# Masked attention with residual layer norm: the lead projections in the attention's bank, scores and maxima in turns, the normalise earlier, and the end in parts

## The diff under test

- A lead projection, that is a "prj" at the start of block 0 or 4, is written into the half bank of ot_ps that no attention uses at that time, not into a bank of the ring ("lead").
- In blocks whose number isn't a multiple of 4 the order is now score, maximum, score, maximum (it was maximum, score, score, maximum).
- The normalise of blocks 3 and 7 stands ahead of that block's scores and maxima, not behind them.
- Statistics, deviations, scaling and the adding of the bias of the batch before move to later blocks.
- In the prologue the weights of q and k come in two loads of half the columns, and ScalarE's second copy of a projection ("keep") is a step of its own.
- At the end GpSimd takes the sums of block 5, the second quarter of the output projection stands behind the last attention, and the second half of the rows is finished, scaled and stored in two parts.

```diff
@@ -27,26 +27,31 @@
-    begin = {0: {0: [("prj", (0, 2))], 4: [("prj", (1, 2))]}, 1: {0: [("prj", (3, 1))], 4: [("prj", (3, 2))]}}[pp]
+    lead = {0: {0: (0, 2), 4: (1, 2)}, 1: {0: (3, 1), 4: (3, 2)}}[pp]
     extra = {
-        0: {1: [("o", 0)], 2: [("v", 3)], 3: [("o", 1)], 5: [("o", 2), ("dev", 0)], 6: [("o", 3)], 7: [("prj", (2, 2)), ("conv", 0)]},
-        1: {0: [("scale", 0)], 1: [("prj", (0, 2)), ("dev", 1)], 2: [("prj", (1, 2)), ("scale", 2)], 3: [("prj", (2, 2)), ("conv", 1)],
+        0: {1: [("o", 0)], 2: [("v", 3)], 3: [("o", 1)], 5: [("o", 2)], 6: [("o", 3)], 7: [("prj", (2, 2)), ("dev", 0), ("conv", 0)]},
+        1: {1: [("prj", (0, 2))], 2: [("prj", (1, 2)), ("dev", 1), ("scale", 0)], 3: [("prj", (2, 2)), ("scale", 2), ("conv", 1)],
             4: [("scale", 4)], 5: [("v", 0), ("scale", 6)], 6: [("v", 1), ("conv", 2)], 7: [("v", 2), ("conv", 3)]},
     }[pp]
-    after = {0: {2: [("st", 0)], 4: [("st", 1), ("agg", 0)], 6: [("st", 2)], 7: [("st", 3), ("agg", 1)]}, 1: {}}[pp]
+    after = {0: {2: [("st", 0)], 5: [("st", 1)], 6: [("agg", 0)], 7: [("st", 2)]}, 1: {1: [("st", 3), ("agg", 1)]}}[pp]
     if first:
-        begin = {4: [("prj", (1, 2))]}
+        lead = {4: (1, 2)}
         extra = {0: [("v", 1), ("conv", 3)], 1: [("v", 2)], 2: [("v", 3)], 3: [("prj", (0, 2))], 7: [("prj", (2, 2)), ("conv", 0)]}
         after = {}
     blocks = []
     for n in range(8):
         order = []
         if n % 4 == 0:
-            order += [("mt", n // 4)] + begin.get(n, [])
-        order += [("max", (n, 0)), ("s", (n, 0)), ("s", (n, 1)), ("max", (n, 1))]
+            order.append(("mt", n // 4))
+        if n in lead:
+            order.append(("lead", lead[n]))
         if n % 4 == 3:
             order.append(("norm", 0 if n > 4 else 1))
+        row_steps = [("s", (n, 0)), ("max", (n, 0)), ("s", (n, 1)), ("max", (n, 1))]
+        order += row_steps if n % 4 else [row_steps[1], row_steps[0], row_steps[2], row_steps[3]]
         order += after.get(n, [])
         order += [("att", n - 1)] if n else [("att_before", 7)]
         if n % 4 == 1:
@@ -68,11 +73,17 @@
-PROLOGUE = [("prj", (0, 1)), ("conv", 0), ("prj", (1, 1)), ("max", (4, 0)), ("prj", (2, 1)), ("max", (4, 1)), ("max", (5, 0)),
-            ("conv", 1), ("prj", (3, 1)), ("max", (5, 1)), ("max", (6, 0)), ("prj", (0, 2)), ("max", (6, 1)), ("max", (7, 0)), ("prj", (1, 2)),
-            ("max", (7, 1)), ("prj", (2, 2)), ("conv", 2), ("prj", (3, 2)), ("v", 0)]
+PROLOGUE = [("prj", (0, 1)), ("keep", (0, 1)), ("prj", (1, 1)), ("conv", 0), ("keep", (1, 1)), ("max", (4, 0)), ("prj", (2, 1)), ("keep", (2, 1)),
+            ("max", (4, 1)), ("max", (5, 0)), ("conv", 1), ("prj", (3, 1)), ("keep", (3, 1)), ("max", (5, 1)), ("max", (6, 0)),
+            ("prj", (0, 2)), ("keep", (0, 2)), ("max", (6, 1)), ("max", (7, 0)), ("prj", (1, 2)), ("keep", (1, 2)), ("max", (7, 1)),
+            ("prj", (2, 2)), ("keep", (2, 2)), ("conv", 2), ("prj", (3, 2)), ("keep", (3, 2)), ("v", 0)]
 UNITS = ((0, 0), (1, 0), (1, 1), (0, 1))
+LEAD_HALF = ({(0, 2): 0, (1, 2): 1}, {(3, 1): 0, (3, 2): 1})
...
@@ -310,6 +321,8 @@
             load_xt(0, 1)
             load_adj(0, 1)
             load_adj(0, 2)
+            for n, late in enumerate(("wq2_in", "wk2_in")):
+                sp.dma_start(w_sb[n][:, :, P:D], w_v[n][:, :, P:D]).then_inc(S[late], 16)
             sp.dma_start(w_sb[2][:], w_v[2]).then_inc(w_in[2], 16)
...
-            for f in range(2):
-                store(B - 1, f)
-            for f in range(2):
-                sp.wait_ge(out_st[f], B * 16)
+            store(B - 1, 0)
+            for c in range(2):
+                sp.wait_ge(S["tail_done"], 2 * c + 2)
+                h = slice(T // 2 + 2 * c, T // 2 + 2 * c + 2)
+                sp.dma_start(out_v[B - 1][:, h], y[:, h]).then_inc(out_st[1], 16)
+            sp.wait_ge(out_st[0], B * 16)
+            sp.wait_ge(out_st[1], (B + 1) * 16)
...
@@ -360,6 +376,10 @@
                 pp, j, f = s % 2, 2 * (n % 4) + a, n // 4
                 if j == 0 and s > 0:
                     pe.wait_ge(S["n_done"], n_half(s - 1, f))
+                if j == 0:
+                    for kind, (k, ahead) in (step for step in blocks_of(s // 2, pp)[n] if step[0] == "lead"):
+                        if s + ahead < 2 * B:
+                            pe.wait_ge(S["prj_out"], n_prj(s + ahead, k))
...
+                        if kind in ("prj", "lead") and idx in ((0, 2), (2, 2)) and pp == 0:
+                            pe.wait_ge(xt_in[idx[0] // 2], b * 16 + 32)
+                        if kind == "lead":
+                            f = LEAD_HALF[pp][idx]
+                            if s > 0:
+                                pe.wait_ge(S["n_done"], n_half(s - 1, f))
+                            project((pp + idx[1]) % 2, idx[0], ot_ps[:, f])
                         if kind not in BANKS_OF:
                             continue
-                        if kind == "prj" and idx in ((0, 2), (2, 2)) and pp == 0:
-                            pe.wait_ge(xt_in[idx[0] // 2], b * 16 + 32)
                         if kind == "o":
                             pe.wait_ge(S["n_done"], n_half(s - 1, idx // 2))
                         banks = take(kind, idx, b, pp)
...
-                if kind == "conv":
+                if kind in ("conv", "keep"):
                     continue
                 banks = take(kind, idx, -1, 1)
                 if kind == "prj":
                     if idx == (1, 1):
                         pe.wait_ge(S["wk_in"], 16)
+                    if idx in ((0, 2), (1, 2)):
+                        pe.wait_ge(S[("wq2_in", "wk2_in")[idx[0]]], 16)
...
             end = 2 * B - 1
             pe.wait_ge(S["n_done"], n_half(end, 0))
-            for c in range(2):
-                bank, = take("o", c, B, 0)
-                output(c, bank)
+            bank, = take("o", 0, B, 0)
+            output(0, bank)
             banks = [take("l", 1, B, 0)[0], take("l", 1, B, 0)[0]]
             attend_tile(end, T - 1, 0)
             pe.wait_ge(S["sum_done"], n_sum(end, T - 2))
@@ -512,9 +538,10 @@
                                             start=False, stop=True)
                 last.then_inc(S["l_full"], 1)
             attend_tile(end, T - 1, 1).then_inc(S["pv_done"], 1)
-            for c in range(2, 4):
+            for c in range(1, 4):
                 bank, = take("o", c, B, 0)
-                pe.wait_ge(S["half_done"], 2 * (c - 1))
+                if c > 1:
+                    pe.wait_ge(S["half_done"], 2 * (c - 1))
                 output(c, bank)
...
-            def finish(tiles):
+            def finish(tiles, count):
                 def link(n):
-                    dve.wait_ge(S["y_tail"], n)
+                    dve.wait_ge(S["y_tail"], count * 4 + n)
                 v, r, t = var[:, tiles], near[:, tiles], newton_t[:, tiles]
-                dve.wait_ge(S["near_done"], 4 * B)
+                nc.vector.tensor_scalar(v, mv[:, tiles, 1], EPS, None, ALU.add).then_inc(S["y_tail"], 1)
+                dve.wait_ge(S["near_done"], 4 * B + 2 * count)
                 nc.vector.tensor_tensor(out=t, in0=r, in1=r, op=ALU.mult).then_inc(S["y_tail"], 1)
-                nc.vector.tensor_scalar(v, mv[:, tiles, 1], EPS, None, ALU.add).then_inc(S["y_tail"], 1)
                 link(2)
-                nc.vector.tensor_tensor(out=t, in0=t, in1=v, op=ALU.mult).then_inc(S["y_tail"], 1)
+                nc.vector.scalar_tensor_tensor(out=t, in0=t, scalar=-0.5, in1=v, op0=ALU.mult, op1=ALU.mult).then_inc(S["y_tail"], 1)
                 link(3)
-                nc.vector.tensor_scalar(t, t, -0.5, 1.5, ALU.mult, ALU.add).then_inc(S["y_tail"], 1)
+                nc.vector.scalar_tensor_tensor(out=rstd[:, tiles], in0=t, scalar=1.5, in1=r, op0=ALU.add, op1=ALU.mult).then_inc(S["y_tail"], 1)
                 link(4)
-                nc.vector.tensor_tensor(out=rstd[:, tiles], in0=t, in1=r, op=ALU.mult).then_inc(S["y_tail"], 1)
-                link(5)
             def scale(tiles):
                 for t in range(T)[tiles]:
                     nc.vector.tensor_scalar(y[:, t, :], y[:, t, :], mv[:, t, 0:1], rstd[:, t:t + 1],
-                                            ALU.subtract, ALU.mult).then_inc(S["y_done"], 1)
...
-                            if last and pp == 1 and idx[0] >= 6 and idx[1] == 1:
-                                sum_block(idx[0] - 1)
+                            if last and pp == 1 and idx == (7, 1):
+                                sum_block(6)
...
-            early, late = slice(0, T // 2), slice(T // 2, T)
-            out_banks = [ring.take("o", c, B, 0)[0][0] for c in range(2)]
+            out_banks = [ring.take("o", 0, B, 0)[0][0]]
             sum_banks = [ring.take("l", 1, B, 0)[0][0] for c in range(2)]
-            for c in range(2):
-                residual(B - 1, c, out_banks[c])
-                statistics(B - 1, c)
-            aggregate(B - 1, early)
```

(75 more changed lines are left out.)

## The program it belongs to

```python
# x: (8, 1024, 256) f32, adj: (8, 1024, 1024) bool, four heads of 64
q, k, v = split_heads(x @ Wq), split_heads(x @ Wk), split_heads(x @ Wv)
sim = jnp.einsum('bhid,bhjd->bhij', q, k) * 64 ** -0.5
sim = jnp.where(adj[:, None], sim, -jnp.finfo(sim.dtype).max)
attn = jax.nn.softmax(sim, axis=-1)
out = jnp.einsum('bhij,bhjd->bhid', attn, v)        # back to (8, 1024, 256)
y = x + out @ Wo + bo
return (y - mean(y)) / sqrt(var(y) + 1e-5)          # over the last axis
```

## The kernel as it stood

| | |
|---|---|
| device time, median of 3 runs | 905.89 us (905.4 to 907.14) |
| the profiled execution: its time, its span | 907.27 us, 905.0 us |
| granted TensorE clock, mean | 0.989 |
| busy: PE, DVE, ACT, POOL | 859.1, 756.7, 532.4, 769.5 us |
| busy share: PE, DVE, ACT, POOL | 95%, 84%, 59%, 85% |
| DMA | 44.11 MB, mean 49 GB/s |
| by engine, the chain that ended last | PE 73%, DVE 11%, ACT 9%, POOL 3%, issue 3%, DMA 1% |

### One profiled run, no edit

The page is one execution under the profiler, slowest core; times in us unless marked ns, Lnnn a source line. Parts: engine busy times, 40 slices in busy tenths (PEclk is TensorE's granted clock), DMA queues, the critical chain, the costliest instruction groups (busy, mean ns, idle before and its releaser), DMA issues.

```text
span 905.0 us, 15603 instructions
## 1 busy us (share of the span) xinstructions
PE 859.1 (95%) x5414; PEld 436.2 (48%) x5414; DVE 756.7 (84%) x1845; ACT 532.4 (59%) x893; POOL 769.5 (85%) x510
## 2 busy tenths in 40 slices
PE   8999999999999999999999999999999999999965
PEld 3544455545554455444554445554455444544423
DVE  4788878988888878987888977988888988899864
ACT  4656574467645776467754677547764477644541
POOL 3569998889998898988998989988999889998771
PEclk9999999999999999999999999999999999999988
DMA  5101130001400113001310014000140002100111
GB/s 191 60 24 36 36 93 24 2 13 59 140 25 1 36 59 117 25 12 47 108 48 21 13 59 140 25 1 12 59 140 24 1 13 83 59 1 1 47 47 46
DMA packets 39980, 44.11 MB, mean 49 GB/s; under 512 B 1888, under 2 KB 35808, under 8 KB 39904
## 3 DMA queue, kind: packets, MB, share of 16 engines
q1 hardware_dynamic: 39360, 42.61, 14.7%
q10 hardware_dynamic: 544, 0.52, 0.2%
HBM read 34.73 MB, written 8.39 MB: 48 GB/s over the span
## 4 chain that ended last, share of the span: by engine, by line
PE 73%; DVE 11%; ACT 9%; POOL 3%; issue 3%; DMA 1%; SPq 0%; DVEq 0%; POOLq 0%; ACTq 0%
PE ot_ps L368 22%; PE ps L350 15%; PE ps L401 9%; PE ps L385 8%; PE ps L426 6%; PE ps L410 5%; PE ps L356 5%; DVE ps L547 5%; ACT mask_n L694 4%; DVE ps L530 3%; PE ps L418 3%; POOL psums L849 3%; ACT plain L719 2%; ACT staged L716 1%; DVE psums L538 1%
## 5 line engine op out<-in xcount | busy, mean ns | idle before, releaser
L849 POOL TENSOR_TENSOR psums<-psums,probs 128x1024 f32<-128x1024 f32 x186 | 442.6, 2379 | 22.0 <-ACT probs L703 3.9
L703 ACT ACTIVATE probs<-ps 128x512 f32<-128x512 f32 x512 | 294.8, 598 | 238.2 <-DVE ps L530 213.8
L547 DVE CUSTOM_DVE_ANT_0 ps<-ps,mask_n 128x512 f32<-128x512 f32 x512 | 343.0, 714 | 93.5 <-PE ps L385 93.5
L530 DVE SCALAR_TENSOR_TENSOR ps<-mask_t,ps 128x512 f32<-128x512 uint8 x512 | 323.8, 698 | 10.0 <-PE ps L356 8.9
L368 PE MATMUL ot_ps<-probs,v_sb 128*64 128x512 f32 x1024 | 248.6, 606 | 0.0
L350 PE MATMUL ps<-staged 64*128 64x512 f32 x1536 | 229.3, 401 | 13.3 <-ACT plain L719 10.7
L350 PEld LDWEIGHTS ps<-staged 64*128 64x128 f32 x1536 | 146.4, 186 | 56.1 <-issue 25.7
L385 PE MATMUL ps<-staged 64*128 64x512 f32 x512 | 121.1, 462 | 8.3 <-DVE mx L547 6.1
L368 PEld LDWEIGHTS ot_ps<-probs,v_sb 128*64 128x64 f32 x1024 | 62.4, 136 | 110.6 <-issue 98.2
L356 PE MATMUL ps<-mrow,sel 64*128 64x512 f32 x512 | 105.8, 397 | 0.6 <-DVE mrow L562 0.6
L385 PEld LDWEIGHTS ps<-staged 64*128 64x128 f32 x512 | 51.6, 184 | 112.7 <-issue 55.0
(11 more groups left out here) (69 smaller groups left out, 610.6 us busy)
## 6 DMA issues: line engine op xcount, KB each, us to landing
adj_u<-in_adj_dram SPq DMA_DIRECT2D x32, 256.0 KB, 3.6
mask_t<-in_adjt_dram SPq DMA_DIRECT2D x32, 256.0 KB, 4.0
y<-in_x_dram SPq DMA_DIRECT2D x16, 512.0 KB, 3.8
out_dram<-y SPq DMA_DIRECT2D x16, 512.0 KB, 2.9
xt_sb<-in_xt_dram SPq DMA_DIRECT2D x15, 512.0 KB, 3.7
xt_sb<-in_xt_dram SPq DMA_DIRECT2D x2, 256.0 KB, 3.7
wq<-in_wq_dram ACTq DMA_DIRECT2D x1, 256.0 KB, 3.8
wk<-in_wk_dram ACTq DMA_DIRECT2D x1, 256.0 KB, 6.0
```

The source lines that it names most:

```text
L530: nc.vector.scalar_tensor_tensor(out=banks[h][:], in0=mask_t[:, j, f * HALF:(f + 1) * HALF], scalar=-1.0, in1=banks[h][:], op0=ALU.add, op ...
L547: nc.vector.tensor_tensor_reduce(out=banks[h][:], in0=banks[h][:], in1=mask_n[:, i, a * HALF:(a + 1) * HALF], scale=1.0, scalar=-3.0e38, o ...
L703: nc.scalar.activation(probs[n % RING][:, h, a], banks[h][:], ACT.Exp, scale=SCALE * BIG).then_inc(S["p_ready"], 1)
L849: nc.gpsimd.tensor_tensor(out=psums[:, :, f], in0=psums[:, :, f], in1=both[:, :, a], op=ALU.add).then_inc(S["sum_done"], 1)
```

## Timing with the edit

The edit cost 7.8% of the run time.

The changed kernel takes 976.58 us (975.26 to 976.91); the kernel before took 906.05 us in the same comparison. The ratio is 1.0776, with a 95% interval of 1.0763 to 1.079. The profiled execution took a span of 974.5 us against 905.0 us.

What follows compares the result with a forecast made beforehand. TensorE was taken as the limit, busy 107.44 of 110 us, so gains come from its waits or the two ends: 8 + 1 + 7 + 1 = 17 us, giving 889 us, range 882 to 898.

Steps and rivals of the forecast that it cites:

- this risk: In 128 blocks, the new order makes a score wait 0.2 us for a bank: 26 us, about 915 us; slower 0.06.
- the turns: Order of scores and maxima: may cut TensorE's 6.1 us of waits for VectorE's maxima; 1 us with halved weight loads.
- The lead projections: In the body, scores no longer wait for ScalarE's copy of a projection: 8 of 10.7 us gained.
- The start: Holds some of TensorE's 6.1 us of waits for maxima; 1 us counted for halved weight loads and the new order.
- The end: Last row sums end near 883.5 instead of 890.5, 7 us, and storing by parts gives 1 more.
- the earlier normalise: At the end, normalise comes ahead of the last masks, not behind four VectorE sums; last row sums 7 us earlier.
- storing in parts: At the end of the kernel, storing by parts gives 1 us more.
- VectorE's last two additions: At the end, VectorE's last two sums need 2.5 to 5.5 us, while GpSimd takes two at about 2.4 each.

## Afterwards

### Why the prediction was wrong

**The main cause.** The prediction was 889 us, faster, and the kernel took 976.6 us against 906.1. The whole loss comes from the new order of scores and maxima in a block (a score is masked by VectorE and goes through ScalarE's exponential, a maximum is reduced by VectorE). With the old order put back and all else of the change kept, the kernel took 896.9 us; with the new order alone put into the kernel before, it took 1004.5 us. TensorE's results stand in a ring of six PSUM banks, three pairs, and a block has four steps that take a pair, so the fourth step needs the pair of an earlier step of the same block. In the old order (maximum, score, score, maximum) TensorE computes two scores before it comes back to the first pair, and VectorE has reduced that pair by then. In the new order (score, maximum, score, maximum) it has one maximum and one score to do, and the pair must first be masked by VectorE and then read by ScalarE's exponential. So TensorE waited 84.3 us in 93 waits, one in every block with the new order, 0.91 us on average; with the old order the fourth step waits 5.5 us in all.

**The step that failed.** The prediction named this risk and priced it at 0.2 us for each of 128 blocks, 26 us in all and about 915 us, and gave a slower kernel a chance of 0.06. This term is the one that failed. The prediction did not ask which bank the fourth step gets; it was that step, the second maximum, that waited, and not a score. The profile before held what the answer needs, in these rows of one of its blocks:

```profile
529.20 0.96 PE L350 MATMUL ps<-staged 64*128 64x512 f32 x6
529.65 2.52 DVE L530 SCALAR_TENSOR_TENSOR ps<-mask_t,ps 128x512 f32<-128x512 uint8 x4
...
530.21 0.42 PE L385 MATMUL ps<-staged 64*128 64x512 f32 x2
530.50 2.30 ACT L703 ACTIVATE probs<-ps 128x512 f32<-128x512 f32 x4 [0.48 <-POOL psums L849]
```

A mask takes about 0.63 us (four in 2.52) and an exponential about 0.6, so two masks and the last exponential behind them need about 1.9 us from the first mask to the release, while a score and a maximum (529.20 to 530.63) take TensorE 1.3 to 1.4 us. In the changed kernel 0.2 us before the first mask and 0.15 behind the last exponential came on top. The wait was 0.91 us on average, 4.5 times the price, and it came in each of the 93 blocks. TensorE sets the pace here, at 107.4 busy us of 110 in the kernel before, so its waits go into the time: from the kernel without the turns to the one with them all of its waits together grew from 28.3 to 98.2 us and its busy time from 856.4 to 866.4, which is the 80 us between the two. The prediction counted the turns, together with weights loaded in halves at the start, as a gain of 1 us.

**What holds the bank is the queue, not one engine.** My first reading, that the exponential is too late a reader, was too narrow. Giving the second maximum the pair of the first maximum, with the turns kept, took the exponential out of the wait and made the kernel slower still, 1079.4 us with 149.6 us of waits, since on VectorE the masks of the first score stand ahead of that maximum. Turns that begin with a maximum took 953.7 us with 51.6 us of waits. Issuing the attention of the block before, 1.94 us of work, ahead of the fourth step left 0.2 us of the wait and took 917.8 us, with the turns and the banks unchanged. So the turns cost as much as they do because TensorE has too little to do before the fourth step. The 21 us that remain between 917.8 and 896.9 are no waits, which are 22.5 against 28.3 us in all; TensorE's busy time is 28 us longer for the same matmuls, and why is for the most part not shown. The Trainium skill ("Perfetto Trace Analysis", section "Optimization Strategy") says that consistent bubbles, the same gap repeating on the engine that should be saturated, can mean that there isn't enough PSUM for the next tile. The trace agrees, with 93 gaps of 0.91 us on average, and adds that with the same six banks the order of the steps alone makes or removes them.

**The lead projections: about as forecast, though not run alone.** They were to give 8 of the 10.7 us that scores waited for the copy of a projection out of its bank. That wait is gone, and with the old order kept the stretch from the first score to the last row sums over a whole half of the queries fell from 836.1 us (28.0 to 864.1) to 828.7 us (26.6 to 855.3), by 7.4 us, all that was moved in the body taken together; 9.4 us of waits for exponentials, 1.2 us before, took part of it back.

**The start: the number right, one reason misread.** With the old order kept, the first score moved from 28.0 to 26.6 us, by 1.4 us, where the start and the turns were to give 1; which part of the new start gave it was not run alone. The turns have no share in it. The prediction placed some of the 6.1 us that TensorE waits for VectorE's maxima in the start, but these are seven waits of fourth steps between 165 and 812 us, and 5.5 us of such waits stayed with the old order.

**The end: mis-sized.** It was to give 7 us by the earlier normalise and 1 by storing in parts. From those row sums to the end it took 40.9 us before and 39.2 us with the old order kept, a gain of 1.7 us: the final row sums, of quarters, ended 2.8 us earlier (23.6 us after those and not 26.4), and the stretch behind them, where storing in parts was to help, was 1.1 us longer (15.6 against 14.5). The normalise did come earlier, 7.0 us after the row sums of the whole half and not 16.0. But VectorE's last two additions took 6.57 us, above the 2.5 to 5.5 us that were allowed for, while GpSimd now adds the bias at the same time:

```profile
866.98 5.62 POOL L886 TENSOR_TENSOR y<-y,bias_row 128x1024 f32<-128x1024 f32 x2
867.12 6.57 DVE L564 TENSOR_TENSOR psums<-psums,probs 128x1024 f32<-128x1024 f32 x2 [1.72 <-POOL psums L881]
...
873.74 1.12 PE L528 MATMUL ps<-psums,ones 128*64 128x256 f32 x4 [5.83 <-DVE psums L564]
```

These are rows of the timeline of the kernel with the old order kept. In the kernel before, two such additions took 2.54 us with GpSimd idle (877.65 to 880.2), and the two before them 5.54 us, beside GpSimd's work on the reciprocal and the bias (869.67 to 874.25). No run moves the bias alone: that GpSimd is the cause is argued from these times, not shown by itself. The Trainium skill ("GPSIMD Engine Reference", section "1. Specifications") states that GpSimd shares its SBUF interfaces with VectorE and contends with VectorE instructions that have two SBUF inputs; the trace agrees, 6.57 against 2.54 us for the pair. TensorE then idled 5.83 us and computed the last row sums at a lower clock. The windows (busy us and count of each engine; clock) are of the kernel with the old order, and then of the kernel before:

```profile
874.00:879.00 5.00, 5.00 (x26) 2.69 (x26) 1.72 (x4) 0.07 (x1) 0.00 (x0) 0.55 0.00 0
```

```profile
887.00:891.00 4.00, 4.00 (x34) 1.97 (x30) 2.73 (x8) 0.94 (x4) 0.00 (x0) 1.00 0.00 0
```

The granted clock was 0.55 there, so the matmuls ran mostly at the lower of the two levels, 1.2 GHz, and the row sums took 5.1 us (873.74 to 878.88) where the kernel before, at 1.00, needed 2.8 us. Without the turns, then, the rest of the change came to 896.9 us, inside the forecast range, with 10.5 us of the 17 (by the spans, 905.0 and 894.5): the body about as counted, the end far less.

### What to carry to other kernels

When steps that share a ring of banks are put in another order, write down for each step which earlier step's bank it gets, what the releasing engine has in its queue up to the release, and how much work the producer has until then; if the second sum is smaller than the first, that difference can be paid in every round, as it was here. An order that looks even (big, small, big, small) can be worse than an uneven one that puts the longest work between a bank's fill and its reuse. And when an edit of the banks moves an engine's waits from one releaser to another without shortening them, as here, look at the distance between the two uses of the bank and not at the releaser alone.

### What the runs showed of the hardware

The kernel with the longest waits of TensorE also ran at a lower clock. With the turns and the second maximum on the bank pair of the first, where TensorE waits 1.6 us on average in 94 blocks, the mean granted clock was 0.962, against 0.993 with the old order. With the change as it stands, where the 93 waits are 0.91 us on average, it was 0.993 too. The same eight matmuls of the attention took 1.94 us in one block and 3.32 us in the next, both behind a wait of nearly the same length, and the window from 568 to 578 us had a granted clock of 0.83, so a part of it ran at the lower level, 1.2 GHz. Timeline and window of that kernel:

```profile
559.60 0.50 PE L419 MATMUL ps<-staged 64*128 64x512 f32 x2 [1.65 <-DVE mx L588]
...
560.02 1.94 PE L402 MATMUL ot_ps<-probs,v_sb 128*64 128x512 f32 x8
```

```profile
568.53 0.49 PE L419 MATMUL ps<-staged 64*128 64x512 f32 x2 [1.69 <-DVE mx L588]
...
568.95 3.32 PE L402 MATMUL ot_ps<-probs,v_sb 128*64 128x512 f32 x8
```

```profile
568.00:578.00 10.00, 8.06 (x44) 3.96 (x44) 6.53 (x16) 2.89 (x5) 9.57 (x5) 0.83 0.16 55
```
